# Matmuls into a bank pair that nothing reads, placed in TensorE's waits of the first and the last group

## The edit

A new function `stir(n)` issues n matmuls of 128 x 512 into the first bank of `pair`, with `sel` as weights and as moving operand. It is called ahead of the wait of each of the 16 `turn_p` of group 0 (four each, 64 in all; the first also waits for `sel_ready`), and in group 15 ahead of the waits of `reduce` 6 and 7 (12 and 8), `var` (4), `rstd` (12), the first `out_` (9), the first `turn_m` (13) and the first `ffn_k` (20), 78 in all. The two `reduce` also wait for the 16th `outer`. Lines behind the new ones move down: L577 becomes L585, L729 L737, L744 L755, L756 L769, L769 L784, L777 L794, L787 L806, L796 L817.

```diff
--- before.py
+++ after.py
@@ -524,6 +524,10 @@
                 hold(pe, emptied, g, (key, 0, 0), *also)
                 return bank[bi], filled[bi]
 
+            def stir(n):
+                for _ in range(n):
+                    mm(pair[:, 0, :], sel[:, 0, :], sel[:].rearrange("p m n -> p (m n)"), start=True, stop=True)
+
             def key(g, _):
                 if first_group(g):
                     pe.wait_ge(loaded_w["wk"], W_COUNT["wk"])
@@ -571,6 +575,10 @@
                             last.then_inc(ps[m][1], 1)
 
             def turn_p(g, n):
+                if first_group(g):
+                    if n == 0:
+                        pe.wait_ge(sel_ready, 1)
+                    stir(4)
                 pe.wait_ge(exped.sem, exped.after(g, n + 1))
                 ps, full = x_bank(("turn_p", n), g)
                 for j in range(4):
@@ -730,6 +738,9 @@
 
             def reduce(g, q):
 
+                if g == G - 1 and q >= 6:
+                    pe.wait_ge(outer.sem, outer.after(g, 16))
+                    stir(12 if q == 6 else 8)
                 m, c = q % 2, q // 2
                 if m == 0:
                     bonus(g, c)
@@ -748,6 +759,8 @@
 
             def var(g, _):
 
+                if g == G - 1:
+                    stir(4)
                 pe.wait_ge(squared.sem, squared.after(g, 2))
                 ps, full = y_bank(("var", 0), g)
                 for q in range(T // TQ):
@@ -759,6 +772,8 @@
 
             def spread_rstd(g, _):
 
+                if g == G - 1:
+                    stir(12)
                 pe.wait_ge(newton.sem, newton.after(g, 11))
                 ps = [y_bank(("rstd", p), g) for p in range(2)]
                 for m in range(2):
@@ -771,6 +786,8 @@
                                 last.then_inc(ps[p][1], 1)
 
             def out_(g, b):
+                if g == G - 1 and b == 0:
+                    stir(9)
                 pe.wait_ge(gated.sem, gated.after(g, 2))
                 ps, full = y_bank(("out", b), g)
                 for c in range(NC):
@@ -778,6 +795,8 @@
                 last.then_inc(full, 1)
 
             def turn_m(g, p):
+                if g == G - 1 and p == 0:
+                    stir(13)
                 pe.wait_ge(ap_n[2].sem, ap_n[2].after(g, NB))
                 ps, full = y_bank(("turn_m", p), g)
                 for q in range(2):
@@ -788,6 +807,8 @@
                 last.then_inc(full, 1)
 
             def ffn_k(g, p):
+                if g == G - 1 and p == 0:
+                    stir(20)
                 pe.wait_ge(mixk.sem, mixk.after(g, NC))
                 ps, full = y_bank(("ffn_k", p), g)
                 for q in range(2):
```

## What the kernel has to compute

```python
q, k, v = hidden @ Wq + bq, encoder @ Wk + bk, encoder @ Wv + bv
attn = softmax(q @ k.T * scale + mask)
x = layernorm((attn @ v) @ Wo + bo + hidden) * gamma + beta

xn = _ln(x, ln1_w, ln1_b); sx = _token_shift(xn, state[:, i1])
# five low-rank mixes of xn and sx give r, k, v, w (decay) and g (gate)
def step(s, rkvw):
    r_t, k_t, v_t, w_t = rkvw
    a = k_t[:, :, :, None] * v_t[:, :, None, :]
    out = jnp.einsum('bhk,bhkd->bhd', r_t, u * a + s)
    return (a + w_t[:, :, :, None] * s, out)
att = group_norm(outs) * gn_w + gn_b
x = x + att * g @ Wo.T
xn2 = _ln(x, ln2_w, ln2_b); sx2 = _token_shift(xn2, state[:, i0])
rr = jax.nn.sigmoid((xn2 + sx2 * ffn_maa_r) @ ffn_Wr.T)
kk = jnp.square(jax.nn.relu((xn2 + sx2 * ffn_maa_k) @ ffn_Wk.T))
x = x + rr * (kk @ ffn_Wv.T)
```

## Baseline

| | us |
|---|---|
| median of 3 runs | 2274.32 (2273.31 to 2276.19) |
| profiled execution | 2273.57 |
| its span, first to last instruction | 2271.8 |
| TensorE busy | 2143.0 (94%) |
| VectorE busy | 1953.2 (86%) |
| ScalarE busy | 1260.9 (56%) |
| mean granted TensorE clock | 0.970 of full speed |

### Profiler output for the unedited kernel

How to read it: one execution, slowest core, us unless ns; L and a number is a source line. 1 busy time by engine, 2 the same in 40 slices (tenths; PEclk the granted TensorE clock), 3 DMA queues, 4 the chain that set the end, 5 groups by cost and what they waited for, 6 DMA issues and landing times. The chain is left out here.

```text
span 2271.8 us, 41733 instructions
## 1 busy us (share of the span) xinstructions
PE 2143.0 (94%) x14176; PEld 1477.1 (65%) x14176; DVE 1953.2 (86%) x4863; ACT 1260.9 (56%) x4405; POOL 585.4 (26%) x700
## 2 busy tenths in 40 slices
PE   7796999999999999999999999999999999999876
PEld 4574766667676666767667676766767676676533
DVE  2277989989898998989899898989989898998982
ACT  5555383845738384573838457383845738384312
POOL 1312232142223214222331422232142223314200
PEclk7898999999999999999999999999999999999977
DMA  8001001010010101001010100101010010100000
GB/s 282 31 20 31 2 11 50 11 50 11 16 35 11 50 11 50 11 16 36 11 50 11 50 11 14 38 11 50 11 50 11 11 41 11 50 2 29 1 19 10
DMA packets 48978, 69.88 MB, mean 31 GB/s; under 512 B 20512, under 2 KB 26656, under 8 KB 48768
## 3 DMA queue, kind: packets, MB, share of 16 engines
q1 hardware_dynamic: 48768, 67.21, 9.0%
HBM read 50.42 MB, written 16.78 MB: 30 GB/s over the span
## 5 line engine op out<-in xcount | busy, mean ns | idle before, releaser
L1237 DVE TENSOR_TENSOR_SCAN st<-ws,st 128x256 f32<-128x256 f32 x1024 | 637.7, 686 | 0.1
L866 ACT ACTIVATE probs_or_mixes<-probs_or_mixes,least 128x128 f32<-128x128 f32 x1024 | 399.0, 403 | 100.1 <-DVE least L1184 99.1
L1226 DVE TENSOR_TENSOR st<-bank_pair,kT 128x1016 f32<-128x1016 f32 x256 | 308.2, 1204 | 87.9 <-PE bank_pair L721 87.9
L1247 DVE TENSOR_TENSOR st<-st,rT 128x1024 f32<-128x1024 f32 x256 | 318.1, 1243 | 0.0
L1126 POOL TENSOR_SCALAR rstd<-rstd 128x1 f32<-128x1 f32 x96 | 26.6, 277 | 1099.9 <-ACT cin L899 599.9
L1184 DVE CUSTOM_DVE_ANT_0 probs_or_mixes<-bank,nmask 128x128 f32<-128x128 f32 x1024 | 231.2, 285 | 82.4 <-PE bank L568 76.8
L1120 POOL TENSOR_TENSOR probs_or_mixes<-probs_or_mixes 128x512 f32<-128x512 f32 x160 | 190.2, 1221 | 341.2 <-DVE probs_or_mixes L1278 341.2
L866 ACT ACTIVATION_READ_ACCUMULATOR probs_or_mixes<-probs_or_mixes,least 128x1 f32 x1024 | 206.7, 202 | 0.0
L721 PE MATMUL bank_pair<-v_hi,sel 32*128 32x256 f32 x1024 | 194.1, 340 | 10.6 <-DVE st L1226 10.4
L721 PE MATMUL bank_pair<-v_lo,sel 32*128 32x256 f32 x1024 | 166.8, 286 | 0.0
L721 PEld LDWEIGHTS bank_pair<-v_hi,sel 32*128 32x128 f32 x1024 | 114.4, 185 | 72.3 <-issue 35.4
(11 more groups left out here) (150 smaller groups left out, 4214.3 us busy)
## 6 DMA issues: line engine op xcount, KB each, us to landing
inputs_turned<-in_ctx_turned SPq DMA_DIRECT2D x16, 512.0 KB, 3.5
inputs_turned<-in_x_turned SPq DMA_DIRECT2D x16, 512.0 KB, 4.4
xin<-in_x SPq DMA_DIRECT2D x16, 512.0 KB, 3.7
x<-xin SPq DMA_DIRECT2D x16, 512.0 KB, 4.1
keep<-x SPq DMA_DIRECT2D x16, 512.0 KB, 3.6
out<-keep SPq DMA_DIRECT2D x32, 256.0 KB, 2.0
nmask<-in_mask SPq DMA_DIRECT2D x16, 128.0 KB, 4.1
wo<-in_wo SPq DMA_DIRECT2D x2, 1024.0 KB, 12.4
```

The source lines that it names most:

```text
L866: last = fn(pr[:, n % 4, j, :], pr[:, n % 4, j, :], ACT.Exp, bias=least[:, n, j:j + 1], scale=-1.0, accum_out=rsum[:, n, j:j + 1])
L1226: tt(dst, src, over(kv, DU, 1), ALU.mult).then_inc(outer.sem, 1)
L1237: last = nc.vector.tensor_tensor_scan(v, ws[:, c].rearrange("p b t -> p (b t)"), v, 0.0, ALU.mult, ALU.add)
L1247: tt(v, v, over(rT[:, u // PER, :], DU, 1), ALU.mult).then_inc(weighed.sem, 1)
```

## Forecast, written ahead of the run

TensorE's lower clock bounds both ends, where its steps and other engines wait on each other. 2273.57 - 7.58 (end) - 0.1 (first group) = 2265.9 us profiled; with 0.75 for the median, 2266.6, range 2264.6 to 2268.4.

## Measured

The edit hardly moved the run time (-0.23%).

The changed kernel takes 2269.18 us (median of 16 runs, 2267.95 to 2273.01) against 2275.32 (16 runs, 2272.87 to 2277.72). The ratio is 0.9977 with a 95% interval of 0.9971 to 0.9984: 5.2 us less, 3.6 to 6.6. (The ratios in this document follow the means of the runs; the two medians here are 6.1 us apart.) The forecast was 7.7 less. The profiled execution spans 2267.5 us, 4.3 less than before.

The account below looks back on a forecast made before the run.

Parts of the forecast that it names:

- The end: Closing stages of the last group: six steps shorter at the upper clock, blocks hidden in waits, 7.58 us less in sum.
- The price of one added matmul: 512 columns in fp32r at a column per cycle: 0.213 us at the upper clock, 0.427 at the lower.
- The first group: Attention of group 0: added work gives back what the upper clock gains, 0.1 us less, 2 on either side.
- the prediction's own sign: Stated test in group 0: forecast wrong if the first group ends over 2 us from 67.8.
- The clock in the first group: TensorE's clock at 1.00 from 10 to 75 us, with TensorE busy nearly all the time.
- rival 2: The clock falls in the first group in spite of the blocks, costing 1.7 to 4.2 us; chance 0.15.
- 1, a fall between blocks at the end: The clock falls again in a gap between the end's blocks, costing 1.8 to 3.1 us; chance 0.15.
- 3, matmuls cheaper than 0.213: In the first group added matmuls cost less than 0.213 us each on the path, 2 to 5 us more gain; chance 0.08.
- 4, no lift by fp32r: At both ends fp32r matmuls don't lift the clock and blocks overrun their waits, giving 2288 us; chance 0.10.

Follow-up runs that it names:

- raise_only: The changed kernel without the first group's blocks and with only the blocks of 12 and 8 at the end; median 2273.35 us, ratio to before 0.9996.
- first_only: The changed kernel without its seven blocks at the end, the fours ahead of `turn_p` kept; median 2277.68 us, ratio to before 1.0012.
- half_blocks: The changed kernel with nothing added in the first group and the last five blocks cut to 2, 6, 4, 6, 10; one run, 2270.78 us.

## Review

### Why the prediction was right or wrong

1. *The end.* The sum was 7.58, the tail gave 7.4 in the changed kernel and in every other that has all seven blocks at these lengths. By steps the gains were 0.87, 0.44, 0.92, 2.98, some 0.45 and 1.71. `out_` and `ffn_k` are 0.1 longer than the rows that I took them from (7.13 and 3.72 for 7.03 and 3.62). The clock rose at 2207.3, 6.2 us after the first added matmul, in the place that was forecast, and every wait but the first was longer than its block. `reduce` 6 was 0.5 us late, where at most 0.2 was forecast; nothing but `reduce` 7 waits for it. raise_only shows that the later blocks are what does it.
2. *The price of one added matmul.* This is the step that failed. I wrote 0.213 from 512 columns at one a cycle. But the rows that I read it from show spreads of 256 columns 0.12 us apart, which is 0.24 for 512. Measured: 0.229 in a long block, 1.03 us from the start of a block of four to that of the transposes behind it, which is 0.92 and 0.11 more. I had 0.85.
3. *The first group.* The forecast was 0.1 us less, and the stretch is 1.8 longer with the clock up (first_only's 43.4 against 41.6). The mechanism in the stretch is as described, TensorE full; the term was mis-sized by the price above, 64 times. The 1.8 would lie inside the 2 us that I allowed on either side, but in the changed kernel's own profile the copy of `share` 1 ends at 72.86, 5.1 us behind the forecast 67.8, which by the prediction's own sign makes this part of it wrong. The forecast also took what is lost in the stretch as lost at the end. It is not, or not all: in first_only nothing of the 1.8 is left at the last `outer` (2171.2 us as before).
4. *The clock in the first group.* It was to be up from 10 to 75 us. In the changed kernel's profile it was down in `query` 1, ahead of the change, and again from 50.1 to 53.5, rival 2 with its 1.7 us; in first_only the second fall did not come. So it happens in some executions. 1.6 (a later start, ahead of the change) + 1.8 (price) + 1.6 to 1.7 (drop) are the 5.0 us at `share` 1. Of these 2.0 are regained by the last `outer` (3.07 late), 0.9 of it by the first `outer`; what regains it stays open.
5. *Rivals.* 1, a fall between blocks at the end, was not seen with full blocks and was seen once with half of them. 3, matmuls cheaper than 0.213, has the wrong sign. 4, no lift by fp32r, is excluded by the clock at 1.00; its sum at the end left out `turn_m`, whose 13 matmuls at 0.427 would have overrun the wait of 4.41 by 1.1 us.
6. *The whole.* 7.6 to 7.7 less expected, 5.2 (3.6 to 6.6) measured. In the two profiles the difference is 4.3: 7.4 less in the tail, 1.6 more in the opening, ahead of the change, and 1.5 more from there to the last `outer`, which is about the drop. The drop in part of the executions and the openings can so make up the missing 2.5 us. How much of it is the price of the blocks stays open: the stretch of first_only says 1.8, its last `outer` nothing, its runs 2.7 with 0.9 to 4.8.

### What to carry to other kernels

Keep TensorE's clock up with added matmuls only where the trace, at the upper clock, shows a wait, and no longer than that wait: at the end, seven waits of 1.7 to 6.5 us took them at no cost and gave 7.4 us, while blocks of four ahead of every transposing step of a stage in which TensorE is nearly full cost 1.8 us more in that stage than the clock gave back. Placing 36 by the waits in place of 64 evenly turned that into 4.5 us of gain in the stretch, 5.7 at the last `outer`. Follow a stretch to a point far behind it before you call it lost or gained: of the 1.8 nothing was left there in the one profile of first_only. Lifting the clock once is of little use (1.4 of 7.4 us); fill each wait behind (half was nearly enough in one run). And read an instruction's price from the distance of its rows, not from columns by cycles.

### What the runs showed of the hardware

- An fp32r matmul of 128 x 512 took 0.229 us in a block of 40 at the upper clock, 16 ns above a column a cycle; from the start of a block of four to the transposes behind it were 1.03 us, 0.11 more than four of those.
- Transposes of 128 x 128 held the clock at 1.00 for 42.5 us where they and the attention's own work filled TensorE for 39.73.
- The clock went back down in the wait of 1.72 us ahead of `var`, when TensorE had done only a `reduce` of 1.07 us since the block before (raise_only), and behind one of 3.02 (half_blocks, ahead of `turn_m`); it stayed up across 2.38 behind a block of 20 (the changed kernel, ahead of `ffn_k`).
- The start of the kernel, ahead of any change, differs from one execution to the next by up to 3.7 us. The copy of `query` 1 starts at 25.7 to 25.9, at 27.3 to 27.6 or at 28.8 to 29.4. In the changed kernel `query` 1 took 5.38 us for 3.69 with the granted clock at 0.50; in first_only `value` took 3.78 for 2.05 and `query` 0 4.92 for 3.62 with the record of the clock at 1.00, so that those were at the lower clock is inferred from their lengths. No block stands in this opening.
